# Two-layer decoder on one core: the ternary experts of the first layer in chunks of four tiles with fetched rows, their outputs added and normalised tile by tile inside the first cross attention

## The chip, the cores and the metric

One core of one Trainium2 chip runs the whole program. The metric is device time in microseconds, one launch from first to last instruction. Before the change three runs gave 2736.61, 2736.93 and 2737.83 us; the median is 2736.93 us.

## The reference, cut to what matters

The input x has 2048 tokens (16 tiles of 128) of 256 numbers. The decoder has two layers; each step adds a function of x to x and applies a layer norm. The first step of the first layer is the one that changes: a mixture of eight "bit" experts plus one shared expert.

```python
def _bitlinear(x, w, nw):               # both linear maps of an expert
    xn = _rmsnorm(x, nw, BIT_EPS)
    xq = _ste(_act_quant(xn), xn)       # per row: s = 127 / max|xn|; round(xn * s) / s
    wq = _ste(_weight_quant(w), w)      # per matrix: -1, 0, 1 times mean|w|
    return xq @ wq
def _mlp(x, wg, wd, ng, nd):            # 256 -> 2 x 128 -> 256
    g, u = jnp.split(_bitlinear(x, wg, ng), 2, axis=-1)
    return _bitlinear(jax.nn.silu(g) * u, wd, nd)
shared = _mlp(xf, sWg, sWd, sNg, sNd) * jax.nn.sigmoid(xf @ W_shared_gate)
probs = jax.nn.softmax(_rmsnorm(xf, gate_norm_w) @ W_gate)   # top 2 of 8 experts
# each expert takes its first C = 192 tokens; out = vmap(_mlp)(x[dispatch], ...)
# routed[token] += weight of the slot * out[slot]; then x + routed + shared, layer norm
```

After it comes a cross attention (called l0x here) with 16 heads of 128 and normalised q and k, then a layer norm, then an attention with a mixture of 16 experts, and the second layer.

## The kernel before

`program` (L2597) emits the steps one after another; each `nc.Block()` is a section in which the five engines run their own written-out instruction lists and meet at its end. SyncE (SP) issues plain DMAs; GpSimd (POOL) issues DMAs with row indices, and computes x ** -0.5 with `ALU.pow`.

`bit_moe` (L2092) is a row of blocks. The first quantises the weights. `turn_and_gate` turns the tokens and projects them to nine logits. The next block ranks the experts, counts, and gives each chosen token a slot, in small instructions each linked to the one before by `Linker`. `bit_units` (L2281) runs twice: first for the shared expert over 16 tiles, while POOL scatters each tile to its slots in HBM (`dispatch`), then over 16 half experts of 96 rows, loaded from `dispatch` and stored to `outputs`. A unit goes through square, scale, round, turn, product, silu, square, scale, round, turn, product, with two units in flight. The last blocks gather two rows per token from `outputs` (L2260), add them with their gates (L2268, L2271), take the row statistics and normalise all tiles (`layer_norm_all`, L1412).

`combine_weights` (L150) multiplies the value and output weights of the cross attention. `cross_attention` (L229) then takes 16 tiles of 4 head groups, s = 4i + g, software-pipelined over five steps: a step of one group scores, attends, turns and projects for different groups. The order of each engine in a step is the order of the code. POOL in a step: at g=1 `stage_x` copies the next tile for turning; at g=3 and g=0 it splits the context; then it computes the roots for q (L641) and for k (L646), which DVE's `maxima` and `scale_k` (L538) wait for; PE's `turn_qk` (L353) waits for `scale_k`.

The attention of the second layer (`rope_attention`, l1a, fetch=4) already adds four rows per token into X by DMA (L1191), copies the tile (L1201), takes its mean and variance, and normalises it (L1019) inside its own loop.

Of the kernel before, what the change touches and what calls it, by code (L numbers as in the profile page):

```python
# [18 lines left out]
P = 128  # L19
T = 16  # L20
# [55 lines left out]
L0X = Attn("l0x", False, True, True, 512, False, None, "norm")  # L76
# [72 lines left out]

def combine_weights(chip, L, sync):  # L150
# [78 lines left out]
def cross_attention(chip, L, prefetch):  # L229
# [36 lines left out]
    with nc.Block() as block:  # L266
# [142 lines left out]
        def _(act):  # L409
# [5 lines left out]

            def copy_pT(s):
# [49 lines left out]

            act.wait_ge(*loaded(n_loads))
# [9 lines left out]
        def _(dve):  # L477
# [74 lines left out]

            def once(i, g, on):
# [43 lines left out]
            nc.vector.memset(B.tick[:, 2:3], 0.0).then_inc(y_read.sem, 1)  # L597
            if qn:
# [8 lines left out]
        def _(pool):  # L607
            def stage_x(i):
                nc.gpsimd.tensor_copy(B.xs[:, :], X[:, i, :]).then_inc(x_staged.sem, 1)

# [17 lines left out]
            def step(i, g, on):  # L628
                s = i * N + g
                if on(0) and g == 1:  # L630
# [11 lines left out]
                if qn and on(0):  # L642
# [3 lines left out]
                    nc.gpsimd.tensor_tensor(B.stat_r[:, 0:4], B.stat_e[:, 0:4], chip.mhalf[:, 0:4], ALU.pow).then_inc(k_rs.sem, 1)  # L646
                if (on(6) and g == 1) or (on(5) and g == 0 and isinstance(i, int) and i == T + 1):
# [3 lines left out]
            stage_x(0)  # L651
            stage_cT(0)
            stage_c(0)
            steps(pool, step)
# [10 lines left out]
    else:  # L665
        made.update({coef: G})
    for signal, k in made.items():
        signal.passed(k)
# [1394 lines left out]
ROWS = CAP_BIT // 2  # L2063
ROUND = float(1.5 * 2 ** 23)
NW = E_BIT + 1


def bit_views(chip, area):
    v = Buffers()
    v.xT = area[:, 0:KT * T * P].rearrange("p (k n) -> p k n", k=KT)  # L2070
    v.acc = area[:, 0:T * D].rearrange("p (t d) -> p t d", t=T)
    at = T * D
    v.wg = area[:, at:at + NW * 512].rearrange("p (e k n) -> p e k n", e=NW, k=KT)
    v.wd = area[:, at + NW * 512:at + NW * 768].rearrange("p (e n) -> p e n", e=NW)
    v.rows = area[:, at:at + 16 * D].rearrange("p (s c d) -> p s c d", s=8, c=2)
    at += NW * 768
    v.nd = area[:, at:at + NW * F_BIT].rearrange("p (e n) -> p e n", e=NW)
# [3 lines left out]
    v.ng = chip.ng  # L2081
# [10 lines left out]
def bit_moe(chip, area, prefetch):  # L2092
# [3 lines left out]
    v = bit_views(chip, area)  # L2096
    E = E_BIT
    loaded = chip.loaded["l0a"]
    link_sem = chip.route
    abs_sum, w_clip, w_inv = B.small[:, 0:2 * NW], B.small[:, 32:32 + 2 * NW], B.small[:, 64:64 + 2 * NW]  # L2100
    wgate = B.wgate


    with nc.Block() as block:

        @block.sync
        def _(sp):
            sp.dma_start(v.ng[:, :, :], dram["l0a_ng"].partition_broadcast(P)).then_inc(loaded.sem, 16)
            sp.dma_start(v.nd, dram["l0a_nd"].partition_broadcast(P)).then_inc(loaded.sem, 16)
            prefetch(sp)  # L2110

        @block.vector
        def _(dve):
# [5 lines left out]
            for k in range(KT):  # L2119
                nc.vector.tensor_scalar(wgate[:, k, 0:E], wgate[:, k, 0:E], chip.vecs[:, 6 + k:7 + k], None, ALU.mult)  # L2120
# [6 lines left out]
            mats = [(v.wg[:, e, :, :].rearrange("p k n -> p (k n)"), v.wgq[:, e, :, :].rearrange("p k n -> p (k n)"), e)  # L2127
                    for e in range(NW)] + [(v.wd[:, e, :], v.wdq[:, e, :], NW + e) for e in range(NW)]
            for w, q, e in mats:
                last = nc.vector.tensor_scalar(w, w, w_inv[:, e:e + 1], -1.0, ALU.mult, ALU.max)  # L2130
            link(last)
            for w, q, e in mats:
# [4 lines left out]
        def _(pe):  # L2137
# [3 lines left out]
                             stop=True).then_inc(chip.placed.sem, 1)  # L2141

# [14 lines left out]
    chip.placed.passed(1)  # L2157
# [9 lines left out]
    place = B.place  # L2167
    with nc.Block() as block:

        @block.vector  # L2170
        def _(dve):
            link = Linker(dve, link_sem)
            bc = lambda a: a.unsqueeze(2).broadcast_to([P, T, E])
            dve.wait_ge(*chip.sq_all(T))
            link(nc.vector.tensor_scalar(B.vall[:, :], B.ssall[:, :], 1.0 / D, 1e-6, ALU.mult, ALU.add))
            dve.wait_ge(*chip.pow_done(1))
            dve.wait_ge(*chip.sigmoids(1))
            link(nc.vector.tensor_tensor(probs, probs, bc(B.rall[:, :]), ALU.mult))
            link(nc.vector.tensor_reduce(B.den[:, :], probs, AX.X, ALU.max))
            link(nc.vector.tensor_tensor(probs, probs, bc(B.den[:, :]), ALU.subtract))  # L2180
            dve.wait_ge(*chip.exp_done(1))
            link(nc.vector.tensor_reduce(B.den[:, :], probs, AX.X, ALU.add))
            link(nc.vector.reciprocal(B.rden[:, :], B.den[:, :]))
            link(nc.vector.tensor_tensor(probs, probs, bc(B.rden[:, :]), ALU.mult))
            top_k(chip, dve, link, probs, E, 2, lambda k: hot[k])
# [701 lines left out]
```

## Time and profile before

| what | value |
|---|---|
| median of three runs | 2736.93 us |
| the profiled execution | 2737.35 us, span 2735.6 us |
| PE busy | 2262.3 us, 83% |
| DVE busy | 1937.0 us, 71% |
| ACT busy | 1677.2 us, 61% |
| POOL busy | 875.2 us, 32% |
| mean granted TensorE clock | 0.909 |

The shares are averages over some twenty stages. The profile's second part cuts the span into 40 slices of 68 us; PE's tenths in the first five are 2, 2, 2, 1, 2 and then 9 for most of the rest; the granted clock's tenths begin 9, 5, 5, 5, 6. The stages before the first attention are read in windows below.

### The profile page before, as it was taken

How to read it: one execution, taken by the hardware profiler on the slowest of the kernel's cores; microseconds unless marked ns; L12 is line 12 of the kernel's file. 1: busy time of each engine (PE TensorE's matmuls, PEld its weight loads, DVE VectorE, ACT ScalarE, POOL GpSimd, SP SyncE). 2: the span in 40 equal slices, each digit the busy share in tenths (PEclk: the TensorE clock that was granted, in tenths of full speed). 3: DMA queues.
4: the chain of work that ended last, by engine and by line, in shares of the span. 5: the costliest groups of instructions: out<-in, count | busy, mean ns of one | idle time of the engine just before them, and what ended most of it. 6: DMA issues, size and time to landing. Idle time of an engine off the chain costs nothing. (4 is left out here: it accounts for less than half of the span.)

```text
span 2735.6 us, 53162 instructions
## 1 busy us (share of the span) xinstructions
PE 2262.3 (83%) x16090; PEld 1884.1 (69%) x16090; DVE 1937.0 (71%) x5241; ACT 1677.2 (61%) x5944; POOL 875.2 (32%) x1072
## 2 busy tenths in 40 slices
PE   2221299999969999999569994899999899999966
PEld 1010289999847777777349994688888789999844
DVE  3876578888857777777587773899999735555544
ACT  3222288888846666666327773788888745555521
POOL 0433334434322222222235552555554201111010
PEclk9555699999989999999769997999999989999988
DMA  5101300000000000000337783111111010000000
GB/s 211 48 19 50 122 5 4 6 6 4 4 1 1 0 0 0 0 0 0 113 121 252 250 251 113 17 19 19 17 19 15 0 39 6 6 6 6 2 0 31
DMA packets 64760, 122.00 MB, mean 45 GB/s; under 512 B 11085, under 2 KB 51312, under 8 KB 62520
## 3 DMA queue, kind: packets, MB, share of 16 engines
q0 software_dynamic: 23568, 63.85, 8.7%
q1 hardware_dynamic: 41128, 57.40, 6.1%
q8 instruction: 28, 0.46, 0.1%
q14 instruction: 36, 0.29, 0.0%
HBM read 99.65 MB, written 24.18 MB: 45 GB/s over the span
## 5 line engine op out<-in xcount | busy, mean ns | idle before, releaser
L903 ACT ACTIVATE p<-bank,nm 128x128 f32<-128x128 f32 x896 | 319.5, 387 | 73.3 <-DVE nm L1076 73.3
L1227 POOL TENSOR_TENSOR work<-work 128x512 f32<-128x512 f32 x128 | 162.4, 1268 | 519.0 <-DVE work L1056 519.0
L146 PE MATMUL bank<-weights_b_r,qko_r 128*128 128x256 f32 x1792 | 287.3, 289 | 0.0
L146 PEld LDWEIGHTS bank<-weights_b_r,qko_r 128*128 128x128 f32 x1792 | 241.0, 191 | 15.9 <-issue 15.3
L146 PE MATMUL bank<-weights_a_r,qko_r 128*128 128x256 f32 x1280 | 235.2, 307 | 1.4 <-DVE qko_r L1070 1.4
L146 PE MATMUL bank<-weights_a_r,xT_hi 128*128 128x512 f32 (+1 forms) x512 | 204.0, 398 | 9.3 <-DVE xT_lo L1004 4.0
L1076 DVE TENSOR_REDUCE nm<-bank 128x4 f32<-128x512 f32 x256 | 164.9, 686 | 62.7 <-PE bank L760 62.7
L903 ACT ACTIVATION_READ_ACCUMULATOR p<-bank,nm 128x1 f32 x896 | 203.7, 227 | 0.0
L146 PE MATMUL bank<-weights_b_r,xT_hi 128*128 128x256 f32 (+1 forms) x640 | 191.7, 337 | 2.2 <-ACT qko L892 2.2
L146 PEld LDWEIGHTS bank<-weights_a_r,qko_r 128*128 128x128 f32 x1280 | 179.8, 191 | 17.4 <-issue 15.3
L760 PEld LDWEIGHTS bank<-qko 64*128 64x128 f32 x2048 | 125.1, 188 | 53.7 <-issue 53.0
L1728 PE MATMUL bank<-weights_a_r,qko_r 128*128 128x256 f32 x1128 | 149.1, 289 | 11.8 <-DVE qko_r L1829 11.8
L1728 PEld LDWEIGHTS bank<-weights_a_r,qko_r 128*128 128x128 f32 x1128 | 139.4, 193 | 22.8 <-DVE qko_r L1829 16.8
L503 DVE TENSOR_TENSOR qko_r<-bank,qko_r 128x512 fp32r<-128x512 f32 x128 | 87.8, 686 | 90.2 <-ACT qko_r L424 90.0
L760 PE MATMUL bank<-qko 64*128 64x128 f32 x2048 | 149.7, 286 | 0.5 <-ACT qko L893 0.5
L883 ACT ACTIVATE qko_r<-bank 128x512 fp32r<-128x512 f32 x128 | 76.6, 598 | 115.8 <-PE bank L776 58.7
L641 POOL TENSOR_TENSOR rqs<-stat_e,mhalf 128x4 f32<-128x4 f32 x64 | 64.5, 1007 | 254.6 <-DVE stat_e L545 254.6
L146 PE MATMUL bank<-weights_a_r,xT_lo 128*128 128x512 f32 (+1 forms) x384 | 141.0, 367 | 0.0
L146 PEld LDWEIGHTS bank<-weights_b_r,xT_hi 128*128 128x128 f32 x640 | 116.7, 195 | 23.5 <-issue 12.7
L365 PE MATMUL bank<-work,weights_a 128*128 128x128 f32 x1024 | 128.5, 280 | 1.2 <-ACT qko L456 0.7
L365 PEld LDWEIGHTS bank<-work,weights_a 128*128 128x128 f32 x1024 | 123.2, 196 | 2.1 <-ACT qko L456 1.0
L146 PE MATMUL bank<-pT_r,ctx_r 128*128 128x512 f32 x384 | 120.2, 421 | 2.7 <-DVE pT_r L508 2.7
(447 smaller groups left out, 6711.6 us busy)
## 6 DMA issues: line engine op xcount, KB each, us to landing
moe_out<-work SPq DMA_DIRECT2D x47, 256.0 KB, 2.7
weights_b<-l0a_wg_in SPq DMA_DIRECT2D x1, 2304.0 KB, 10.6
X<-x_in SPq DMA_DIRECT2D x1, 2048.0 KB, 17.7
weights_a<-l0x_wq_in SPq DMA_DIRECT2D x1, 2048.0 KB, 12.0
weights_a<-l0x_wo_in SPq DMA_DIRECT2D x2, 1024.0 KB, 18.8
weights_b<-l0f_wq_in SPq DMA_DIRECT2D x1, 2048.0 KB, 7.8
weights_a<-l0f_wo_in SPq DMA_DIRECT2D x1, 2048.0 KB, 14.0
moe_rows<-X SPq DMA_DIRECT2D x4, 512.0 KB, 3.0
```

The costliest lines, as they stand in the source:

```text
L146: mm = nc.tensor.matmul(out, x, y, start=(first and n == 0), stop=(last and n == len(ops) - 1), **kw)
L365: mm = nc.tensor.matmul(PQ[:, b * P:(b + 1) * P], W["wq"].whole[:, t, c], B.xT32[:, t * P:(t + 1) * P], start=(t == 0), stop=(t == KT - 1))
L503: nc.vector.tensor_tensor(B.oT[1][:, g % 2, :], PO[:, :], B.oT[0][:, g % 2, :].bitcast(F32), ALU.subtract).then_inc(oT_ready.sem, 1)
L641: nc.gpsimd.tensor_tensor(B.rqs[:, (g - 1) % 2, :], B.stat_e[:, 4:8], chip.mhalf[:, 0:4], ALU.pow).then_inc(q_rs.sem, 1)
L760: mm = nc.tensor.matmul(PSs[a][:, b * P:(b + 1) * P], B.qT[lo:hi, h % 2, b * P:(b + 1) * P], B.kT[lo:hi, h % 2, k * P:(k + 1) * P], start= ...
L883: nc.scalar.activation(B.oT[0][:, (g - j) % 2, :], PO[:, :], ACT.Copy).then_inc(oT_high.sem, 1)
L903: e = nc.scalar.activation(p_buf(h, a)[:, b, :], PSs[a][:, b * P:(b + 1) * P], ACT.Exp, bias=B.nm[:, j:j + 1], accum_out=B.sums[:, h, j:j ...
L1076: nc.vector.tensor_reduce(B.nm[:, 4 * a:4 * a + 4], PSs[a][:, :].rearrange("p (b k) -> p b k", b=4), AX.X, ALU.max, negate=True).then_inc( ...
L1227: nc.gpsimd.tensor_tensor(B.qr[:, :], B.t1[:, :], B.t2[:, :], ALU.add).then_inc(q_roped.sem, 1)
L1728: mm = nc.tensor.matmul(banks[2 + 2 * b + m][:, h * 256:(h + 1) * 256], w[:, b, m, k, h * P:(h + 1) * P], x[:, b, k, :], start=(n == 0), s ...
```

## The change

The blocks of `bit_moe` after the weights become one block. The shared expert's 16 tiles are four chunks of four tiles; the 1536 slots are twelve tiles in three chunks, in which every third tile holds rows of two experts. Statistics and scales are taken for four tiles at once. The rows of the slots are read straight from the input x by token number; the token numbers come from one-hot matmuls, as in the later router. The slot outputs are multiplied by their gate before they are stored. The adding to X, the statistics and the normalising are moved into `cross_attention`: fetches of two rows per token with `compute_op=add`. POOL's steps there are written out in full instead of a hardware loop. The norm weights are loaded per slot.

```diff
-L0X = Attn("l0x", False, True, True, 512, False, None, "norm")
+L0X = Attn("l0x", False, True, True, 512, False, None, "norm", fetch=2)
+def fetch_outputs(chip, i, k):
+    fetched = chip.fetched[i % 2]
+    if k or i >= 2:
+        chip.nc.gpsimd.wait_ge(*fetched(16 * (i // 2 * 2 + k)))
+    chip.nc.gpsimd.indirect_dma_start(chip.X[:, i, :], None, chip.dram["outputs"],
+                                      bass.IndirectOffsetOnAxis(ap=chip.bufs.row[:, k, i:i + 1], axis=0),
+                                      compute_op=ALU.add).then_inc(fetched.sem, 16)
 def combine_weights(chip, L, sync):
...
+        if L.fetch:
+            @block.gpsimd
+            def _(pool):
+                for k in range(L.fetch):
+                    fetch_outputs(chip, 0, k)
+                    fetch_outputs(chip, 1, k)
 def cross_attention(chip, L, prefetch):
...
+                if L.fetch and on(0) and g == 1:      # ACT
+                    new_square(i + 1)
+                if L.fetch and on(0) and g == 1:      # DVE, in once()
+                    new_mean(i + 1)
+                if L.fetch and on(0) and g == 2:
+                    new_variance(i + 1)
+                if L.fetch and on(0) and g == 3:
+                    new_x(i + 1)
+            def stage_new(i):                         # POOL
+                if i < T:
+                    pool.wait_ge(*chip.fetched[i % 2](16 * L.fetch * (i // 2 + 1)))
+                if i:
+                    pool.wait_ge(*x_turned(i))
+                    pool.wait_ge(*chip.kept(i))
+                nc.gpsimd.tensor_copy(B.xs[:, :], X[:, i, :]).then_inc(chip.new_in.sem, 1)
+            def keep_x(i):
+                pool.wait_ge(*x_staged(i + 1))
+                nc.gpsimd.tensor_copy(X[:, i, :], B.xs[:, :]).then_inc(chip.kept.sem, 1)
...
+                if L.fetch and on(0):                 # POOL, first in a step
+                    if g == 0:
+                        stage_new(i + 1)
+                    if g == 3:
+                        new_rstd(i + 1)
+                    if g == 3:
+                        keep_x(i + 1)
...
+                if L.fetch and on(0) and g >= 2 and i + 2 < T:   # after the two roots
+                    fetch_outputs(chip, i + 2, g - 2)
 def bit_moe(chip, area, prefetch):
-    turn_and_gate(chip, X, v.xT, wgate, NW, raw, loaded, 32)
...
-    for shared in (True, False):
-        bit_units(chip, v, w_clip, shared)
...
-    layer_norm_all(chip, stats_made=True)
+            def weigh_x(c):                           # DVE; 128 x 1024
+                nc.vector.tensor_tensor(in_tiles(x_rows(c), D), x, w, ALU.mult).then_inc(prod.sem, 1)
+            def round_x(c):
+                for j in range(CH):
+                    x = x_rows(c)[:, j * D:(j + 1) * D]
+                    q = nc.vector.tensor_scalar(x, x, one(A, c, j), ROUND, ALU.mult, ALU.add)
...
+                for n in range(2 * T):                # DVE, slot_ids
+                    m = nc.vector.tensor_scalar(v.on_lane[:, n, :], chip.iota_b[:, :], smod[:, n:n + 1], None, ALU.is_equal)
...
+            weigh_x(0) ... round_x(0..3)              # DVE's order
+            probabilities(); hidden(0); places(); slot_ids(); hidden_stats(0); tokens()
+            chosen_gates(); gate_ids(); hidden(1); gates_by_slot(); hidden_stats(1)
+            round_hidden(0); output_rows(); hidden(2); hidden_stats(2); round_hidden(1); add_shared(0)
+            hidden(3); hidden_stats(3); round_hidden(2); add_shared(1)
+            weigh_x(4); largest_x(4); mean_square(4); round_hidden(3); x_scales(4, 5, 1); round_x(4)
+            add_shared(2); weigh_x(5); largest_x(5); mean_square(5); add_shared(3)
+            x_scales(5, 6, 2); round_x(5); weigh_x(6); largest_x(6); mean_square(6)
+            hidden(4); hidden_stats(4); x_scales(6, 7, 3); round_x(6); round_hidden(4)
+            hidden(5); hidden_stats(5); round_hidden(5); hidden(6); hidden_stats(6); round_hidden(6)
+            def fetch(s):                             # POOL
+                nc.gpsimd.indirect_dma_start(v.xin[:, s * D:(s + 1) * D], None, dram["x"].rearrange("t p d -> (t p) d"),
+                                             bass.IndirectOffsetOnAxis(ap=B.token_row[:, s:s + 1], axis=0)
+                                             ).then_inc(rows_in[s // CH].sem, 16)
```

The comments naming the engines and the lists that join calls with semicolons are added here; the code has one call a line. SP stores a chunk when ACT has scaled it: `sp.wait_ge(*written(c + 1))`, and the block ends when all three stores have landed.

## Rows read from the trace of the kernel before

**Rows 1.** Stretches: length, busy PE, PEld, DVE, ACT, POOL, clock, DMA share, GB/s
```profile
47.00:66.60 19.60, 14.96 (x64) 7.38 (x64) 0.17 (x1) 9.79 (x16) 2.81 (x1) 0.99 0.00 0
66.60:81.30 14.70, 1.11 (x16) 1.02 (x16) 11.35 (x78) 0.31 (x1) 0.36 (x2) 0.50 0.38 125
81.30:169.30 88.00, 21.92 (x96) 8.22 (x96) 70.39 (x336) 27.42 (x113) 50.74 (x64) 0.50 0.06 18
169.30:254.10 84.80, 21.87 (x96) 10.71 (x96) 66.35 (x320) 24.82 (x112) 17.05 (x32) 0.50 0.13 36
254.10:300.40 46.30, 0.00 (x0) 0.00 (x0) 25.26 (x64) 0.00 (x0) 30.35 (x32) 0.50 0.33 93
300.40:308.20 7.80, 0.00 (x0) 0.00 (x0) 2.93 (x10) 4.04 (x8) 2.94 (x1) 0.50 0.00 1
308.20:319.30 11.10, 9.07 (x32) 7.38 (x32) 5.53 (x8) 4.78 (x8) 0.00 (x0) 0.82 0.00 0
```
**Rows 2.** Waits, 81.3 to 169.3 us: total us, times, longest
```profile
PE bank L2409 <- DVE work L2459: 58.6, 16, 9.2
```
**Rows 3.** Gathers of the adding stage; then what DVE's L2268 waited for
```profile
L2260 POOL DMA_INDIRECT weights_b<-outputs,row x32: 942/946/1032, 256.9 to 295.8; - x32
...
  DMA weights_b<-outputs,row: 19.2, 16
```
**Rows 4.** DVE instructions by line or in time: durations of shapes the block uses
```profile
L1085 DVE TENSOR_TENSOR p<-p,rs x64: 1224/1224/1227, 803.3 to 1311.5; 128x1024 f32<-128x1024 f32 x64
...
L534 DVE TENSOR_TENSOR p<-p,rs 128x512 f32<-128x512 f32 x16 | 11.1, 692 | 0.5
...
93.71 0.72 DVE L2456 TENSOR_SCALAR work<-work,unit 128x256 f32<-128x256 f32 x2
...
162.99 0.29 DVE L2456 TENSOR_SCALAR work<-work,unit 128x128 f32<-128x128 f32 x1
...
L2478 DVE SCALAR_TENSOR_TENSOR hid<-bank,unit,sg 128x128 f32<-128x128 f32 (+1 forms) x32 | 11.2, 349 | 11.6 <-ACT sg L2381 11.1
...
L2497 DVE SCALAR_TENSOR_TENSOR weights_b<-bank,cg,X 128x256 f32 (+1 forms) x16 | 7.7, 482 | 1.5 <-PE bank L2429 1.1
...
L2452 DVE TENSOR_SCALAR unit<-unit 128x1 f32<-128x1 f32 (+1 forms) x64 | 10.9, 203 | 0.3
...
L1580 DVE TENSOR_SCALAR weights_a<-iota_b,slot_mod x64: 240/246/254, 1369.9 to 1403.5; 128x128 bf16<-128x128 bf16 x64
```
**Rows 5.** DVE in time: the last instruction of the routing to the one-hot
```profile
74.10 0.23 DVE L2189 CAST hot_b<-p 128x128 bf16<-128x128 f32 x1
```
**Rows 6.** ACT in time: a 1024-wide activation
```profile
319.30 1.06 ACT L256 ACTIVATE X_r<-weights_a 128x1024 fp32r<-128x1024 f32 x1 [1.33 <-PEq L175]
```
**Rows 7.** Attention l0x: four tiles as a stretch; then POOL, DVE, PE in time
```profile
400.00:503.40 103.40, 103.40 (x714) 94.32 (x713) 87.17 (x200) 90.98 (x253) 42.40 (x56) 1.00 0.02 5
...
441.73 1.01 POOL L641 TENSOR_TENSOR rqs<-stat_e,mhalf 128x4 f32<-128x4 f32 x1 [3.81 <-DVE stat_e L545]
...
417.92 0.69 DVE L538 TENSOR_TENSOR work<-bank,stat_r 128x512 f32<-128x512 f32 x1 [0.32 <-POOL stat_r L646]
...
419.51 0.60 PE L353 MATMUL bank<-ident,work 128*128 128x128 f32 x4
```
**Rows 8.** Attention l1a: fetches of its loop; one wait for them; its start
```profile
L1191 POOL DMA_INDIRECT X<-moe_out,slot_row x56: 1552/1574/2398, 1703.3 to 2104.2; - x56
...
1733.72 0.56 POOL L1201 COPY xs<-X 128x256 f32<-128x256 f32 x1 [2.32 <-DMA X<-moe_out,slot_row]
...
1691.17 0.39 POOL L1201 COPY xs<-X 128x256 f32<-128x256 f32 x1 [0.43 <-DMA X<-moe_out,slot_row]
...
1694.37 0.45 PE L742 MATMUL bank<-ident,xs 128*128 128x128 f32 x1 [30.61 <-DVE xs L1019]
```
**Rows 9.** Start of l1a in time: a DVE and a POOL instruction side by side
```profile
1700.75 2.03 DVE L726 SCALAR_TENSOR_TENSOR weights_b_r<-weights_b,weights_a_r 128x1024 fp32r<-128x1024 f32 x1
...
1701.65 1.44 POOL L1235 TENSOR_TENSOR work<-t1k,t2k 128x128 f32<-128x128 f32 x1
```

More of the change, by code:

```diff
@@ L649, in step @@
                     nc.gpsimd.tensor_tensor(B.rstd[:, 0:1], B.ve[:, 0:1], chip.mhalf[:, 0:1], ALU.pow).then_inc(ln_rstd.sem, 1)
[L651 to L654, printed above, removed]
+            if not L.fetch:
+                stage_x(0)
+                stage_cT(0)
+                stage_c(0)
+                steps(pool, step)
+            else:
+                stage_new(0)
+                new_rstd(0)
+                keep_x(0)
+                stage_cT(0)
+                stage_c(0)
+                for s in range(G + LAG):
+                    step(s // N, s % N, lambda k: 0 <= s - k < G)
     made = {
@@ L2170, in _ @@
         @block.vector
         def _(dve):
-            link = Linker(dve, link_sem)
+            link = Linker(dve, route)
             bc = lambda a: a.unsqueeze(2).broadcast_to([P, T, E])
[L2174 to L2178, printed above, removed]
@@ new lines, in output_rows, with gates_by_slot @@
+            def output_rows():
+                for c in range(2):
+                    link(nc.vector.tensor_scalar(B.none[:, :], place[:, c, :], 0.0, chip.spare[:, 0:1], ALU.is_equal, ALU.mult))
+                    link(nc.vector.scalar_tensor_tensor(out=B.rowf[:, c, :], in0=place[:, c, :], scalar=-1.0,
+                                                        in1=B.none[:, :], op0=ALU.add, op1=ALU.add))
+                nc.vector.tensor_copy(B.row[:, :, :], B.rowf[:, :, :])
+            def gates_by_slot():
+                dve.wait_ge(*inverted(2))
+                link(nc.vector.tensor_reduce(slot_gate, gate_ps.rearrange("p (v c) -> p c v", v=3), AX.X, ALU.add))
@@ new lines, in _ @@
+            dve.wait_ge(*loaded(32))
+            weigh_x(0)
+            weigh_x(1)
+            largest_x(0)
+            weigh_x(2)
+            largest_x(1)
+            weigh_x(3)
+            largest_x(2)
+            largest_x(3)
+            x_scales(0, SHARED, 0)
+            for c in range(SHARED):
+                round_x(c)
+            dve.wait_ge(*chip.logits(1))
+            probabilities()
+            hidden(0)
+            places()
+            slot_ids()
+            hidden_stats(0)
@@ new lines, in _ @@
+            tokens()
+            chosen_gates()
+            gate_ids()
+            hidden(1)
+            gates_by_slot()
+            hidden_stats(1)
+            round_hidden(0)
+            output_rows()
+            hidden(2)
+            hidden_stats(2)
+            round_hidden(1)
+            add_shared(0)
+            hidden(3)
+            hidden_stats(3)
+            round_hidden(2)
+            add_shared(1)
+            weigh_x(4)
+            largest_x(4)
+            mean_square(4)
@@ new lines, in hidden_root @@
+            def hidden_root(c):
+                pool.wait_ge(*ms2(c + 1))
+                nc.gpsimd.tensor_tensor(st(8 + RS, c), st(8 + MS, c), chip.mhalf[:, 0:CH], ALU.pow).then_inc(rs2.sem, 1)
+            pool.wait_ge(*tokens_made(1))
+            for s in range(4):
+                fetch(s)
+            hidden_root(0)
+            fetch(4)
+            fetch(5)
+            hidden_root(1)
+            for s in range(6, 10):
+                fetch(s)
+            hidden_root(2)
+            fetch(10)
@@ L2533, in prepare @@
+    for s in (prod, amax, quant, quantb, turned, copied, up, silu, hid, ss2, prod2, amax2, ms2, rs2, inv2, coef2, quant2,
+              quantb2, turned2, copied2, down, written):
+        s.passed(CHUNKS)
+    for s in rows_in:
+        s.passed(16 * CH)
 def prepare(chip, first_loads):
```

895 lines of the change are left out of this document (572 added, 323 removed).

## The prediction, made before the changed kernel was seen

> **What bounds the kernel now.** I read the stages first, as busy time per engine in stretches of the first 320 us [rows 1]. The change touches only the stretch from 47.2 us to the end of the first cross attention (l0x, near 760 us). Until 308.2 us that stretch is seven separate blocks, and in none of them does TensorE (PE) set the time: it is busy 15.0 of 19.6 us in the gate projection, but 21.9 of 88.0 and 21.9 of 84.8 us in the two passes over the experts, and 0 in the 46.3 us that add their outputs and the 7.8 us that normalise. In the two passes VectorE (DVE) is busy 70.4 and 66.4 us. The rest is the chain of one unit at a time: PE waited 58.6 us in 16 waits for DVE's rounded rows [rows 2]. Each unit is one tile (128 rows) or half an expert (96), and has 21 DVE instructions (336 in 16 units), about half of them on a single column, where the price is overhead. In the adding stage POOL's queue is the bound: 32 gathers of 0.95 us with 0.30 us between them, 1.25 x 32 = 40 us; DVE waited 19.2 us for them [rows 3].
>
> In the attention it is different: PE is busy 103.4 of 103.4 us and its clock is granted at 1.00 (2.4 GHz), while DVE is at 87.2, ACT at 91.0 and POOL at 42.4 us; four tiles pass in that stretch, 25.85 us each [rows 7]. What is put there is free until it makes PE wait.
>
> **What goes.** Everything between 47.2 and 308.2 us is replaced by one block. 261.0 us stand against the sum of that block.
>
> **The new block, along DVE.** DVE does most of the work, so I add up its instructions in the order written. Prices [rows 4]: 1.22 us for 128x1024 (a whole chunk of four tiles), 0.69 for 128x512, 0.36 for a rounding of 128x256 and 0.28 for 128x128 (0.72 us for two in a row), 0.35 for a hidden product, 0.48 for an add from PSUM, 0.20 for a column operation. These include a semaphore link or overlap by 0.08 us.
> - Weights, until 47.2 us: two extra column operations on DVE and two roots on POOL, hidden behind 18 weight roundings. 0.3 us, so DVE starts at 47.5.
> - Shared expert, first half: 4 products and 4 maxima of 128x1024 are 9.8; one set of scales for all four chunks 1.1; 16 roundings 5.8. That is 16.7, to 64.2. The logits were at 63.2 and run beside it on PE and ACT.
> - Routing to the one-hot: 66.6 to 74.3 before, hence 7.5 us after its first start [rows 5]. The POOL root ahead of it is gone (done in the weight block), but ACT now has two 1024-wide copies of 1.06 us [rows 6] and a table load ahead of the exponential; I charge 2.4 us. To 74.1.
> - Hidden product of chunk 0 (4 x 0.30 and one 0.69) 2.0; places 1.9 (the positions matmuls run beside the hidden product). To 78.0.
> - Slot ids: eight small ones 2.4, and 32 one-hots of 128 bf16 columns. In the later router 64 triples of such instructions took from 1369.9 to 1403.5, 0.53 a triple, 0.175 each: 5.6. To 86.0. Then statistics 0.85, a wait for 32 narrow matmuls and three small ones 2.3, gates 2.2, gate ids 2.1, hidden product 2.0, gates by slot 0.8: 10.2, to 96.2.
> - The rest without a wait: six hidden statistics 5.1; seven roundings of hidden chunks at 2.4 (five column operations, 4 x 0.28, one product) 16.8; output rows 1.0; five hidden products 10.0; 16 adds of the shared expert 7.6; three chunks of fetched rows, product, maximum and mean 7.7, scales 3.3, roundings 4.4. Together 55.9, to 152.1.
> - End: ACT rounding 0.6, turn 0.7, copy 0.6, product 1.3, four scalings 1.7, the store to landing 3.5: 8.4 us that nothing hides. 160.5.
> - Waits in the last three chunks: each hidden chunk needs squares on ACT, then a POOL root of 1.0 us, and only chunk 4 has other work to cover it. I take 8 us. If the cover is better it is 0; if DVE idles as in the pass of the shared expert (70.4 busy of 88.0), some 96 us of work become 120 and the waits are 16; at a worse share 30.
> The block ends at 168.5, and 308.2 - 168.5 = 139.7 us go. What is hidden: 12 fetches of tokens on POOL (1.25 each, 15 us, with their roots between them) from about 89 to 110, wanted by DVE only from 115; the bigger norm-weight load at 24 us lies beside the weight roundings; PE's products and turns, 2 x 21.9 us of busy time now at the granted 0.50 (1.2 GHz), which I expect to stay.
>
> **The attention.** Its start: four fetches with addition run beside the 11.1 us of weight products [rows 1] and take two landings of 3.9 in a row, about 8. Then the first tile is normalised before it is turned. In the later attention that does the same, the first copy started at 1691.17 and the turn at 1694.37, 3.2 us, where now it is 0.5: +2.7 us [rows 8].
> Each tile: DVE +1.2 us (sum, mean, variance, normalise), ACT +0.7 (a square with its sum), POOL two issues of 1.57, a root of 0.6 and one more copy [rows 8]. Per tile DVE has 25.85 - 21.8 = 4.1 us free and ACT 3.1, so no engine becomes the bound. The order does matter. POOL's two roots of a step (1.0 us each) feed DVE, and now stand behind the wait for the second fetch, issued right before it. Between the roots of g=3 and the next step POOL has 1.0 us of context work and 3.81 us idle [rows 7], 4.8 in all. It gets issue 1.6 + 0.15, landing 2.3, copy 0.4, context 1.0 = 5.45, and starts about 0.6 later, because at g=3 the fetch and the root delay DVE's normalisation and its division. So both roots are some 1.2 us late once per tile. DVE's scaling of k started at 417.92 and lasts 0.69; PE's turn of it began at 419.51 [rows 7]: slack 0.9, and 0.3 us reaches PE, plus something by ACT's exponentials. I take 0.5 a tile, 16 x 0.5 = 8; bounds are 0 and the whole lateness with the fetch at its longest, 2.0 a tile, 32.
>
> One rule speaks against the change. POOL and DVE: where DVE's two-input 128x1024 operation met a POOL addition, it took 2.03 instead of 1.22 us and the addition 1.44 [rows 9]; the longest fetch was 2.40 against 1.57 [rows 8]. The Trainium skill (SBUF — State Buffer, "SBUF: two separate sides") says the pair of ports that the two share is an exclusive lock, held for a whole instruction, and that descriptors written by GpSimd wait for it. By that rule each fetch beside DVE's two-input products would stretch; by the row it does so rarely, 1.57 being the middle of 56.
>
> **Sum.** 2737.35 (the profiled execution, 0.4 above the median) - 139.7 + 2.7 + 8 = 2608.4; against the median 2608.
>
> **Rivals.**
> 1. The block's chain isn't covered: DVE's order fits badly, and waits are 30 instead of 8 us. For: PE's 58.6 us of waits now. Against: chunks of four and three to four in flight. 2630.
> 2. POOL's wait is paid in full each tile, 2.0 us: 2608 - 8 + 32 = 2632. For: the 3.81 us of room is less than what comes. Against: it is only lacking by about 1 us.
> 3. Better: no waits in the block, no loss in the attention: 2592. For: the order looks interleaved by need.
> 4. Slower: the landing of the accumulated fetch stands ahead of POOL's roots, and every microsecond beyond the room goes into every tile. From a loss of (139.7 - 2.7)/16 = 8.6 us a tile it decides, a landing of some 12 us instead of 3.9. At 14 us: about 2780. Against: the later attention waits 2.3 us for it [rows 8] and has the same form.
> 5. It doesn't do what it says: the fused block takes about 250 instead of 121 us because ACT serialises it. Against: each chunk gives ACT at most seven passes of 1024 columns, 7 x 7 x 1.06 = 52 us [rows 6], and the gate projection 10 [rows 1]. 2737.
>
> **Numbers.** Forecast 0.62, rival 1 0.13, rival 2 0.13, rival 3 0.08, rival 4 0.03, rival 5 0.01. About 0.2% (5.5 us) is what a measurement tells from no change. Faster 0.96, same 0.01, slower 0.03. The range 2588 to 2648 takes in rivals 1 to 3 and most of rivals 1 and 2 together (2608 + 22 + 24 = 2654).
>
> **What would show it.** The first matmul of the weight products (L192 now, at 308.2) near 168.5. DVE near 100 us busy in the fused block, idle under 20. Tile period in the attention between 25.9 and 26.9 us, with POOL waiting about 2.3 us for a fetch once a tile. The rest of the kernel, from the end of that attention, as long as now. Wrong if the block ends after 190, if PE waits over 2 us a tile on roots, or if later stages move.

## The result, and the profile after

| | before | after |
|---|---|---|
| median of the runs | 2736.98 us (4 runs) | 2663.28 us (4 runs, 2662.48 to 2667.54) |
| ratio, 95% interval | | 0.973 (0.972 to 0.975) |
| the profiled execution | 2737.35 us, span 2735.6 us | 2663.86 us, span 2662.1 us |
| mean granted TensorE clock | 0.909 | 0.926 |

The change takes 73.7 us off; 128.6 us were predicted, and 2663 lies outside the predicted range of 2588 to 2648. Two large errors of opposite sign stand behind that. The fused block is 19 us better than its sum, and the attention loses some 86 us instead of 8.

First the page of the profile after: busy time, share of the span and instructions of PE, then PE and its clock in the 40 slices of 66.6 us.

```profile
PE 2276.4 (86%) x16018; PEld 1906.3 (72%) x16142; DVE 1862.9 (70%) x4831; ACT 1683.3 (63%) x5901; POOL 877.7 (33%) x1031
...
PE   2458888889699999997589984999999899999966
...
PEclk9569999999799999999689996999999999999988
```

The slow start is now two slices long instead of nearly five. But the slices after it, which are the attention, stand at 8 where the same work showed 9 before.

The windows say how much of each: length, busy PE, PEld, DVE, ACT, POOL, clock, DMA share, GB/s. The first seven rows cut the fused block where the prediction's terms do: first half of the shared expert, routing to the one-hot, hidden product with places, slot ids, up to the gates by slot, the rest, the end. Then come the weight products with the start of the attention, and four tiles of it.

```profile
47.52:61.89 14.37, 13.69 (x63) 7.07 (x63) 14.23 (x29) 8.94 (x21) 0.00 (x0) 1.00 0.00 1
61.89:71.14 9.25, 4.14 (x36) 3.07 (x35) 6.70 (x61) 8.26 (x13) 0.00 (x0) 0.64 0.25 87
71.14:74.50 3.36, 2.40 (x27) 2.01 (x25) 3.16 (x11) 2.72 (x13) 0.00 (x0) 0.50 0.00 0
74.50:82.00 7.50, 2.74 (x16) 1.95 (x16) 7.32 (x41) 3.49 (x7) 0.00 (x0) 0.73 0.00 1
82.00:90.32 8.32, 2.84 (x68) 2.48 (x69) 7.38 (x26) 0.80 (x5) 5.31 (x5) 0.50 0.20 56
90.32:140.28 49.96, 20.57 (x113) 9.80 (x111) 44.50 (x165) 30.16 (x107) 17.41 (x18) 0.53 0.11 33
140.28:149.14 8.86, 1.90 (x10) 0.74 (x10) 0.00 (x1) 4.10 (x10) 0.00 (x0) 0.50 0.35 118
...
149.10:163.10 14.00, 9.20 (x32) 7.49 (x32) 6.84 (x14) 6.78 (x12) 7.29 (x7) 0.85 0.42 68
399.80:527.30 127.50, 113.62 (x712) 100.93 (x712) 91.49 (x216) 94.59 (x260) 60.98 (x72) 0.92 0.07 12
```

The weight products start at 149.14 us; before they followed the stretch that ended at 308.2 [rows 1]. That is 159 us saved. In the attention four tiles take 127.5 us against 103.4 [rows 7]. PE is busy 10 us longer for nearly the same number of matmul records (712 and 714; its clock is 0.92 instead of 1.00) and idle for 13.9 us. A tile takes 32.0 us in the mean (31.2 to 33.0), 6.15 more than before; fourteen of the sixteen fetch, 14 x 6.15 = 86 us, and the last, behind which nothing is fetched any more, takes 26.6. The start of the next attention, taken as POOL's first root there, is 698.40 us against 767.75 before, so 69 us are left of the 159. The rest of the kernel is the same within some 4 us: 1967.6 us from the last root of this attention (694.44) to the end, 1969.9 before.

Why the attention is slow stands in the waits of the four tiles (engine, tile and line, what it waited for, us in total, times, longest):

```profile
DVE stat L575 <- ACT work L470: 13.0, 4, 3.3
PE bank L146 <- issue: 12.6, 4, 3.2
...
POOL xs L669 <- DMA X<-outputs,row: 8.9, 4, 2.3
...
DVE xs L592 <- POOL new_rstd L673: 4.6, 4, 1.2
```

The first row is the gap passed on: ACT's L470 squares the product for k, and DVE sums the squares. POOL waits once a tile for a landing, 2.3 us, and PE once a tile for 3.2 us. The two belong together, as the stretch in time around step g=0 of one tile shows (start, duration, engine, line; PE and POOL):

```profile
427.50 1.65 POOL L155 DMA_INDIRECT X<-outputs,row  x1 [0.18 <-issue]
...
429.03 0.66 PE L370 MATMUL bank<-ident,work 128*128 128x128 f32 x4 [0.51 <-DVE xT_lo L525]
431.44 0.39 POOL L669 COPY xs<-X 128x256 f32<-128x256 f32 x1 [2.30 <-DMA X<-outputs,row]
431.81 0.44 POOL L682 TENSOR_TENSOR ctx_r<-t1k,ones 128x128 fp32r<-128x128 f32 x1
432.33 0.45 POOL L684 TENSOR_TENSOR ctx_r<-t1k,ctx_r 128x128 fp32r<-128x128 f32 x1
432.74 1.04 POOL L716 TENSOR_TENSOR rqs<-stat_e,mhalf 128x4 f32<-128x4 f32 x1
432.88 1.34 PE L146 MATMUL bank<-weights_a_r,ctx_r 128*128 128x512 f32 x3 [3.20 <-issue]
434.02 0.63 PE L146 MATMUL bank<-X_r,xT_hi 128*128 128x512 f32 x1
```

POOL issues the second fetch of the new tile at the end of g=3, and the first thing in g=0 is the staging of that very tile, which waits for the landing. Behind it stands the split of the transposed context, L682 and L684, and PE's product for k reads that split. PE had finished at 429.69 and started 0.1 us after the split was done. After this gap its matmuls of 128x512 take 0.63 us where the same ones take 0.39 in the next step: the granted clock is down at 0.50. It isn't low for the same time in every tile: for 3.4 us of PE's work behind the gap that ends at 432.88, for 5.7 behind the one that ends at 400.19. At half the clock that costs about 1.7 and 2.8 us (an estimate from these two lengths), and these tiles are 31.6 and 32.7 us long.

Before the change, the split was done at 437.92 and PE wanted it at 439.30. The rows of the kernel before for the same place:

```profile
436.92 0.46 POOL L614 TENSOR_TENSOR ctx_r<-t1k,ones 128x128 fp32r<-128x128 f32 x1
437.46 0.46 POOL L616 TENSOR_TENSOR ctx_r<-t1k,ctx_r 128x128 fp32r<-128x128 f32 x1
...
439.30 0.93 PE L146 MATMUL bank<-weights_a_r,ctx_r 128*128 128x512 f32 x3
```

That is a slack of 1.4 us, and 4.5 us were put ahead of it (fetch 1.65 and 0.18, landing 2.30, copy 0.39): 3.1 us, the wait that PE shows. It could have been worked out from the trace of before.

### The profile page after: what moved, and what is told of

It is laid out like the page before. It is cut to its first block and busy times, and to the rows that moved or that the text cites. A ratio compares the mean times of both kernels' runs of the same rounds, so it can differ in the third digit from the quotient of the medians.

```text
span 2662.1 us, 51913 instructions
## 1 busy us (share of the span) xinstructions
PE 2276.4 (86%) x16018; PEld 1906.3 (72%) x16142; DVE 1862.9 (70%) x4831; ACT 1683.3 (63%) x5901; POOL 877.7 (33%) x1031
## 5 line engine op out<-in xcount | busy, mean ns | idle before, releaser
L146 PE MATMUL bank<-weights_a_r,xT_hi 128*128 128x512 f32 (+1 forms) x512 | 210.2, 410 | 9.3 <-DVE xT_lo L1093 4.0
L529 DVE TENSOR_TENSOR qko_r<-bank,qko_r 128x512 fp32r<-128x512 f32 x128 | 87.8, 686 | 91.3 <-ACT qko_r L446 91.2
L539 DVE TENSOR_REDUCE nmr<-bank 128x4 f32<-128x512 f32 x128 | 87.8, 686 | 53.7 <-PE bank L328 37.8
```

The costliest lines, as they stand in the source:

```text
L146: mm = nc.tensor.matmul(out, x, y, start=(first and n == 0), stop=(last and n == len(ops) - 1), **kw)
L529: nc.vector.tensor_tensor(B.oT[1][:, g % 2, :], PO[:, :], B.oT[0][:, g % 2, :].bitcast(F32), ALU.subtract).then_inc(oT_ready.sem, 1)
L539: nc.vector.tensor_reduce(B.nmr[:, 0:4], by_head(PS[:, :]), AX.X, ALU.max, negate=True).then_inc(nmax_raw.sem, 1)
```

## The experiments

There were twelve runs, of eleven kernels (e5_again repeats e5_fetch_g01); the last four have a section of their own. "Next stage" is the start of the following attention in the trace (767.75 us before, 698.40 after); it leaves out the scatter of later stages, some 3 us. The tile period is the usual distance between two stagings.

| kernel | median us | next stage | tile period |
|---|---|---|---|
| after | 2663.3 | 698.4 | 32.0 (mean; 31.2 to 33.0) |
| e1_fetch_early | 2603.4 | 633.0 | 27.34 |
| e2_ctx_first | 2609.6 | 641.1 | 27.9 |
| e3_no_fetch | 2580.0 | 611.3 | 25.86 |
| e4_filler | 2644.2 | 673.8 | 30.1 |
| e5_fetch_g01 | 2586.2 | 618.7 | 26.18 |
| e6_split_first_g13 | 2602.4 | 635.3 | 27.4 |
| e7_normalise_late | 2593.9 | 625.4 | 26.74 |
| e8_block_alone | 2578.0 | 609.4 | 25.87 |

### e1_fetch_early: the landing gets a step of time

```diff
-                if L.fetch and on(0) and g >= 2 and i + 2 < T:
-                    fetch_outputs(chip, i + 2, g - 2)
+                if L.fetch and on(0) and g in (1, 2) and i + 2 < T:
+                    fetch_outputs(chip, i + 2, g - 1)
```

> The changed kernel with one edit: the two fetches of tile i+2 are issued in steps g=1 and g=2 of tile i instead of g=2 and g=3. Theory A (the landing of the second fetch, issued right ahead of the staging of the same tile, stands in POOL's queue before the split of the transposed context, and PE waits for that split): the wait of 2.3 us goes in each of the 14 tiles that fetch, PE's idle time of 3.2 us with it, and the clock stays at 1.00. Tile period 25.9 us, 14 x 6.2 = 87 us back: 2577 us (2571 to 2584). Theory B (the fetches cost by being there: 2 x 1.65 us of POOL per tile, and DVE slowed beside them): only the landing comes back, at most 14 x 2.3 = 32 us: 2631 us or more.

Measured: 2603.4 us (2602.2 to 2604.8), 60 us back, twice what theory B allowed and 27 us short of theory A. The wait for the landing and PE's wait for the split are gone and the clock is at 1.00, so theory A holds for the larger part. But each tile is 1.5 us longer than the 25.85 of before. Four tiles of e1_fetch_early as a window:

```profile
394.02:503.40 109.38, 105.59 (x715) 94.61 (x714) 90.89 (x216) 94.19 (x260) 61.53 (x74) 1.00 0.09 14
```

And PE's only wait in 140 us of its loop:

```profile
PE bank L370 <- DVE xT_lo L525: 4.7, 5, 1.0
```

PE waits 1.0 us a tile for DVE, which is late since g=3, as this stretch shows:

```profile
414.23 1.63 POOL L155 DMA_INDIRECT X<-outputs,row  x1 [0.18 <-issue]
...
415.27 1.21 POOL L673 TENSOR_TENSOR new_rstd<-new_ve,mhalf 128x1 f32<-128x1 f32 x1
...
416.52 0.41 DVE L592 TENSOR_SCALAR xs<-xs,new_mean,new_rstd 128x256 f32<-128x256 f32 x1 [1.15 <-POOL new_rstd L673]
416.84 0.17 DVE L551 RECIPROCAL rs<-sums 128x4 f32<-128x4 f32 x1
```

The root of the new tile now stands right behind the fetch of g=2, DVE's normalisation waits 1.15 us for it, and the division of the step is queued behind the normalisation. The same wait is in the kernel after (4.6 us in four tiles, above).

### e2_ctx_first: the split ahead of the wait

```diff
                 if L.fetch and on(0):
-                    if g == 0:
-                        stage_new(i + 1)
...
                     stage_cT(i)
+                if L.fetch and on(0) and g == 0:
+                    stage_new(i + 1)
```

> The changed kernel with one edit: at g=0 POOL splits the transposed context first and only then waits for the landing and stages the new tile; fetches stay at g=2 and g=3, both roots of the step still stand behind the landing. Theory A (PE waits for the split): its product of k can start 2.6 us earlier, some 0.5 us after its last work; the roots, ready by about 2.0 and 3.0 us after the landing, are then just in time. Period 26.3 us, 2583 us (2575 to 2605). Theory P, as predicted blind (the roots behind the landing are what reaches PE, the split is not): next to nothing comes back, 2655 us or more.

Measured: 2609.6 us (2609.4 to 2610.2). 54 us come back although the roots still stand behind the wait for the landing. Theory P, the one I had predicted from, falls: PE was waiting for the split. (The first root does start 0.8 us earlier than in the kernel after, 4.4 instead of 5.2 us behind the start of the fetch, since the split now runs while the rows are under way; that PE doesn't wait for it is seen in the rows, here and in e6_split_first_g13.) The time is still 4 us outside what A gave, and the rows show why (POOL and PE, and one product of DVE):

```profile
397.79 1.65 POOL L155 DMA_INDIRECT X<-outputs,row  x1 [0.18 <-issue]
...
398.88 1.07 POOL L682 TENSOR_TENSOR ctx_r<-t1k,ones 128x128 fp32r<-128x128 f32 x1
...
399.92 0.69 DVE L560 TENSOR_TENSOR p<-p,rs 128x512 f32<-128x512 f32 x1
...
400.02 0.90 POOL L684 TENSOR_TENSOR ctx_r<-t1k,ctx_r 128x128 fp32r<-128x128 f32 x1
...
401.02 0.94 PE L146 MATMUL bank<-weights_a_r,ctx_r 128*128 128x512 f32 x3 [1.04 <-issue]
401.70 0.39 POOL L669 COPY xs<-X 128x256 f32<-128x256 f32 x1 [0.78 <-DMA X<-outputs,row]
```

The fetch of g=3 now stands ahead of the split. L682 seems to take 1.07 us instead of 0.46, but its record begins 0.56 us before the fetch's own ends (397.79 + 1.65 = 399.44) and it is done 0.51 us after that. L684 really takes longer, 0.90 instead of 0.46 us, beside DVE's product L560, which reads `p` and `rs`. By these rows PE's wait of 1.04 us is made of these 0.44 us and, for the rest, of the fetch in front.

### e3_no_fetch: the same loop without the fetches

```diff
-                if L.fetch and on(0) and g >= 2 and i + 2 < T:
-                    fetch_outputs(chip, i + 2, g - 2)
```

> The changed kernel without the fetches inside the loop: for tiles 2 to 15 the experts' outputs are not added (that part of the computation is left out), everything else stays, the normalisation tile by tile too. Theory A: all of the loss hangs on the order of issue and staging, so this gives what e1_fetch_early gives, 2575 us, within 3 us of it. Theory B: it is faster than e1_fetch_early by what the fetches cost wherever they stand, 14 x 1 us or more, and only it reaches 2577 us. If the added instructions of the normalisation cost anything, the tile period is above the 25.85 us of the kernel before.

The waits for these fetches are left out with them. Measured: 2580.0 us (2577.9 to 2584.9). Four tiles take what they took before, within 0.1 us; in e3_no_fetch:

```profile
383.57:486.99 103.42, 103.42 (x714) 94.29 (x713) 91.37 (x216) 92.79 (x261) 47.29 (x65) 1.00 0.02 5
```

DVE works 91.4 instead of 87.2 us and ACT 92.8 instead of 91.0, and PE doesn't notice: the normalisation in the loop costs nothing. So the whole loss hangs on the fetches and the waits for them. That this kernel is 23 us faster than e1_fetch_early contradicts what A expected and left open whether the rest was the price of a fetch (theory B) or once more its place.

### e4_filler: what the clock costs

```diff
+                    if g == 0 and on(1) and on(4):
+                        pe.wait_ge(*k_ready(s))
+                        for _ in range(14):
+                            nc.tensor.matmul(PK[:, :], B.xT[0][:, 0:P], W["wk"].hi[:, 0:512], start=True, stop=True)
                     if g == 0:
                         pe.wait_ge(*cT_staged(i + 1))
```

> The changed kernel with one addition: at g=0 of each tile from the second on, PE runs 14 matmuls of 128x512 into the bank of k, overwritten afterwards, before it waits for the split context. At 2.4 GHz they take 14 x 0.23 = 3.2 us, as long as the wait. Theory C (of the 6.2 us a tile, about 3.7 are idle time and the rest is PE's work at 1.2 GHz for some 7 us after it): the granted clock stays near 1.00 through the step, and 14 x 2.5 = 35 us come back, 2628 us (2615 to 2640), less if PE reaches the filler later than its own wait. Rival D (the lower clock costs nothing, since PE waits for other engines in that step anyway, or it falls all the same): 2660 us or more.

Measured: 2644.2 us (2642.5 to 2644.7), 19 us back by the medians and 25 us by the start of the next stage. The filler covers the gap and the clock holds. In e4_filler, PE in time, and one tile as a window:

```profile
444.16 3.46 PE L389 MATMUL bank<-weights_a_r,xT_hi 128*128 128x512 f32 x14
...
447.63 0.97 PE L146 MATMUL bank<-weights_a_r,ctx_r 128*128 128x512 f32 x3
```

```profile
446.20:476.30 30.10, 29.55 (x194) 26.09 (x193) 23.01 (x55) 23.66 (x65) 15.41 (x19) 1.00 0.07 13
```

With the wait unchanged and useless work in it, a tile is 1.9 us shorter. So of the 6.15 us a tile 1.9 is the lower clock behind the gap, where I had expected 2.5: I had taken PE's work at the lower clock as some 7 us in each tile, and it is 3 to 6. The rest is the wait for the split (3.2), PE's wait for DVE (0.5, the L370 row of the kernel after) and half a microsecond that I can't place.

### e5_fetch_g01: both fetches out of the way

```diff
-                if L.fetch and on(0) and g >= 2 and i + 2 < T:
-                    fetch_outputs(chip, i + 2, g - 2)
+                if L.fetch and on(0) and g < 2 and i + 2 < T:
+                    fetch_outputs(chip, i + 2, g)
```

> The changed kernel with its fetches in steps g=0 and g=1 (behind the roots of the step), so that one whole step lies between the second fetch and POOL's root of the new tile at g=3, and two and a half before the next staging. Theory E (what e1_fetch_early kept losing, 1.5 us a tile, is DVE's normalisation of the new tile at g=3: it waits for a root that stands behind the fetch of g=2): tile period 25.9 us, 2580 us (2575 to 2585), the time of e3_no_fetch. Rival B (each fetch costs something wherever it stands): tile period 27.3 us as in e1_fetch_early, 2603 us.

Measured: 2586.2 us (2584.3 to 2588.0), and 2584.5 on a second occasion (below). Period 26.18: of the 1.5 us that e1_fetch_early kept losing, 1.2 are back. Theory E holds; theory B is left with at most 0.3 us a tile. PE's matmuls wait for nothing any more; what is left shows in the waits of its weight loads, once a tile before the scores (L328), and in e3_no_fetch there is none:

```profile
PEld bank L328 <- issue: 1.0, 4, 0.3
```

What it waits for, the profile doesn't name. Four tiles of e5_fetch_g01:

```profile
387.43:492.14 104.71, 104.64 (x714) 94.29 (x713) 90.60 (x216) 93.63 (x261) 61.57 (x73) 1.00 0.09 15
```

POOL's 61.6 us are the same as in the kernel after (61.0 in its four tiles), fetches included. Only their place has changed, and it is worth 77 us. This kernel leaves nothing out and beats both: 0.945 of before (0.943 to 0.946), 0.971 of after.

### e6_split_first_g13 and e7_normalise_late: single causes

e6_split_first_g13 is e2_ctx_first with its fetches at g=1 and g=3:

```diff
-                if L.fetch and on(0) and g >= 2 and i + 2 < T:
-                    fetch_outputs(chip, i + 2, g - 2)
+                if L.fetch and on(0) and g in (1, 3) and i + 2 < T:
+                    fetch_outputs(chip, i + 2, g // 2)
```

> e2_ctx_first with its first fetch at g=1 instead of g=2; the second stays at g=3, so its landing still stands ahead of both roots of the next step, and only of these. This measures the one term that was predicted for the attention, the lateness of the roots: 0.5 us a tile. Theory A: period 26.4 us, 2580 + 14 x 0.5 = 2587 us (2580 to 2594). If the lateness of the roots reaches PE in full, as the rival in the prediction had it, 2.0 us a tile: 2608 us, no better than e2_ctx_first.

Measured: 2602.4 us (2600.2 to 2604.8), period 27.4. Neither number was met in the way it was meant. A step of it in time, POOL and PE:

```profile
424.25 0.95 POOL L684 TENSOR_TENSOR ctx_r<-t1k,ctx_r 128x128 fp32r<-128x128 f32 x1
...
425.30 0.93 PE L146 MATMUL bank<-weights_a_r,ctx_r 128*128 128x512 f32 x3 [1.07 <-issue]
425.78 0.40 POOL L669 COPY xs<-X 128x256 f32<-128x256 f32 x1 [0.58 <-DMA X<-outputs,row]
...
426.37 1.04 POOL L716 TENSOR_TENSOR rqs<-stat_e,mhalf 128x4 f32<-128x4 f32 x1 [0.20 <-DVE stat_e L571]
...
427.88 1.01 POOL L721 TENSOR_TENSOR stat_r<-stat_e,mhalf 128x4 f32<-128x4 f32 x1 [0.47 <-DVE stat_e L577]
```

Both roots wait for DVE here, 0.20 and 0.47 us, and not for the landing ahead of them: the lateness of the roots, my one term for the loop, doesn't exist in this order. What PE waits for, 1.07 us, is again the split behind the fetch of g=3, its second half taking 0.95 us, beside L560 once more.

e7_normalise_late is e1_fetch_early with `new_x(i + 1)` at g=3 called behind `divide(s, i, g)`:

```diff
-                if L.fetch and on(0) and g == 3:
-                    new_x(i + 1)
...
                         divide(s, i, g)
+                    if L.fetch and on(0) and g == 3:
+                        new_x(i + 1)
```

> e1_fetch_early (fetches at g=1 and g=2) with DVE's normalisation of the new tile at g=3 moved behind the division of that step. Theory E: the root still comes 1.2 us late, but DVE divides first and nothing waits behind it; PE turns the new tile only at the end of g=3. Period 25.9 us, 2581 us (2576 to 2588). Rival F (it is POOL's own roots of g=3, shifted by the fetch and the root of the new tile, that make PE late): as e1_fetch_early, 2603 us.

Measured: 2593.9 us (2590.0 to 2594.2), period 26.74: 0.6 of the 1.5 us, between the two theories. The division is no longer blocked, but PE still waits 0.4 us a tile for DVE's `xT_lo` in the next step. Blocking the division was one part of the harm, the late root itself the other. That part the edit has even made worse: the product L560 of the division now runs beside the root, whose record is 1.57 us in 12 of 14 tiles where it was 1.21 in e1_fetch_early, and DVE's normalisation still waits 0.45 us for it.

### e8_block_alone: what the fused block is worth

```diff
-L0X = Attn("l0x", False, True, True, 512, False, None, "norm", fetch=2)
+L0X = Attn("l0x", False, True, True, 512, False, None, "norm")
```

> The fused block of the changed kernel, with the attention as it was before: no fetches, no normalisation of the new tiles (the experts' outputs are left unadded and the first layer norm is left out). It measures the block's share of the change. From the starts of the weight products, 308.27 before and 149.14 after, 159 us: 2737 - 159 = 2578 us (2574 to 2583). By the prediction's sum of the block it would be 2737 - 140 = 2597 us. Against e5_fetch_g01 it gives the price of normalising tile by tile: 2 to 4 us by the start of the attention (2.4 us), 0 in the loop.

Measured: 2578.0 us (2575.9 to 2581.7), the 159 us of the block to the microsecond. Against e5_fetch_g01 the new parts of the attention cost 8 us by the medians and 9 by the next stage: 2.4 us is its later start (the first turn of a tile stood at 319.86 before and at 163.13 after, 156.7 us saved where the block gave 159.1), 14 x 0.3 us is the period, and 1.9 us lie between its end and the first root of the next stage, where POOL waits 3.4 us instead of 1.5 (in e3_no_fetch it is 1.5 too; I haven't followed that further).

### Four more kernels: what sets the block

> e5_fetch_g01 once more, as the base of the three that follow: 2586 us (2583 to 2589).

> e5_fetch_g01 with DVE's normalisation of the new tile behind the division of g=3, as in e7_normalise_late. If the last 0.32 us of a tile (26.18 against 25.86 us) are DVE's wait for the root of the new tile, they go: 14 x 0.3 = 4 us, 2582 us. If they come from elsewhere: 2586 us, no change.

> e5_fetch_g01 with the maximum over a chunk of rows (128x1024) taken twice in the fused block, 7 more DVE instructions of 1.22 us that nothing uses; in a row they start 1.14 us apart, 8.0 us in all. If DVE's order of instructions sets the block's time from end to end, as the prediction's sum assumed: 2586 + 8 = 2594 us. If ACT, PE or the fetches of tokens set it in part: less, 2586 us at the extreme.

> e5_fetch_g01 with the squares of the hidden rows taken twice on ACT in the fused block, 28 more activations of 128x124, about 1.2 us for each of the 7 chunks, 8.2 us in all. If DVE sets the block, ACT's addition is hidden in the four shared chunks and reaches DVE only in the last two or three, where DVE waits 0.8 us for these very squares: 2.4 to 3.6 us, 2589 us. If ACT were the bound: 2594 us.

The edits of the last two, in the fused block:

```diff
+                nc.vector.tensor_reduce(B.hid[:, 0, CH * c:CH * c + CH], in_tiles(x_rows(c), D), AX.X, ALU.max,
+                                        apply_absolute_value=True)
                 nc.vector.tensor_reduce(st(AM, c), in_tiles(x_rows(c), D), AX.X, ALU.max,
...
+                for j in range(CH):
+                    nc.scalar.activation((B.hid, B.sg)[j // 2][:, j % 2, 0:P - 4], v.hid[:, c % 2, j * F_BIT:(j + 1) * F_BIT - 4],
+                                         ACT.Square, accum_out=B.sg[:, 1, P - 4 + j:P - 3 + j])
```

Measured: e5_again 2584.5 us (2580.8 to 2589.7), e9_both 2588.5 (2584.5 to 2590.6), e10_dve_more 2595.5 (2592.6 to 2596.7), e11_act_more 2591.5 (2588.0 to 2594.7). e9_both gains nothing: the last 0.3 us a tile are not DVE's wait for the root. The wait of the weight loads at L328 is in this kernel too; its cause stays open.

For the other two the totals scatter by as much as the effect, so I take the block's length in the trace, from DVE's first product to the first weight product: 101.6 us in the kernel after, 110.5 in e10_dve_more (47.68 to 158.21) and 108.4 in e11_act_more (47.00 to 155.38); in the eleven traces without such an addition it is 101.4 to 102.8. Seven instructions added to DVE, 8.0 us of them, cost 7.7 to 9.1 us: DVE has next to no slack at these seven places, which lie from the block's start to its last chunk. ACT's addition was to be hidden in the shared chunks, and it isn't: 5.6 to 7.0 of its 8.2 us show. In e11_act_more:

```profile
DVE weights_b L2687 <- ACT weights_b L2418: 8.0, 6, 2.0
```

In the kernel after the same wait (L2684 for ACT's squares) is 1.6 us in two times. DVE waits for the squares of a chunk straight after its maximum, in each chunk, so ACT has next to no slack there, though it is busy only 58 of the block's 101.6 us. The block is one chain that runs through DVE and, for the squares, through ACT; adding up DVE alone gives its length only while these squares are on time.

## Why the prediction was wrong

**The block's start and cover: right.** DVE started at 47.52 (47.5 predicted). The token fetches and the larger load are hidden, as was said, and PE's work too, though its clock didn't stay at 0.50 throughout: it was 1.00 in the first 14.4 us. DVE sets the length, by e10_dve_more, but ACT's squares have next to no slack beside it, by e11_act_more, and that wasn't in the prediction.

**The block's sum: 121.0 us predicted from 47.5, 101.6 measured, too high in nearly every term.** In order: 16.7 against 14.4; routing 9.9 against 9.25; 3.9 against 3.4; slot ids 8.0 against 7.5; 10.2 against 8.3; the rest with its waits 63.9 against 50.0; the end 8.4 against 8.9. Two things are behind it. The waits in the last chunks were taken as 8 us and are 3.8 (0.81 and 1.12 us, then 0.77 and 1.12). And my prices were durations, "including a link or overlap by 0.08". In the trace after, instructions that don't wait for each other start before the last one ends: 16 roundings of 128x256 take 4.29 us, 0.27 each, where I charged 0.36 [rows 4]; the seven steps of a hidden rounding with its 5 column operations take 1.9 us and not 2.4. The mean duration of one stays near the price charged, as DVE's rows of the stretch from 90.3 to 140.3 us show (busy time, mean ns of one):

```profile
L2706 DVE TENSOR_SCALAR weights_b<-weights_b 128x128 f32<-128x128 f32 x28 | 6.2, 296 | 0.2
...
L2662 DVE TENSOR_SCALAR weights_b<-weights_b 128x256 f32<-128x256 f32 x12 | 3.4, 349 | 0.1
```

28 x 296 ns would be 8.3 us; they occupied 6.2. The busy time divided by the count, 0.22 and 0.28 us, is the price for a row of them.

**The attention's start: +2.7 us predicted, 2.4 measured.**

**"Each tile: no engine becomes the bound": right.** e3_no_fetch, with all the added work of DVE and ACT, has the period of before.

**"I take 0.5 a tile, bounds 0 and 2.0": the step that failed.** 6.15 us a tile, 14 times. I had POOL's queue right (issue 1.65, landing 3.8 to 4.0 us from the issue, 3.9 predicted, the wait 2.3), and followed only its last items, the roots. The split of the context stands between the staging and the roots. I counted it as 1.0 us of length and didn't ask who waits for it. It has 1.4 us of slack and got 4.5 us put ahead of it; the roots, for which I gave a slack, wait for DVE in e6_split_first_g13. The upper bound was therefore not one: it priced the wrong consumer. Two things came on top that I had not put in at all. A gap in PE brings its clock down, worth 1.9 us by e4_filler. And the fetch in front of the new tile's root holds up DVE's normalisation: it is what e1_fetch_early kept losing, and 1.2 of those 1.5 us came back when the fetch was moved.

The Trainium skill says of this clock (TensorE: Matmul & The Clock Gate, "Part 1: The HAM clock gate (the "warmup" mystery)") that it follows how busy PE has been recently. The trace agrees: 0.50 behind the 3.2 us gap, 1.00 through the whole step in e4_filler.

**The rule that spoke against the change** did no harm where the prediction looked for it. The 28 fetches of the loop took 1.63 to 1.65 us each, 27 of them beside DVE's products L564 and L529; but these read one of their two inputs from `bank`, in PSUM, and no fetch of the loop lay beside L560, whose inputs both lie in SBUF. So nothing here shows what such a product does to a fetch. What L560 met was POOL's computing, and that did stretch (last section).

**The rivals.** The rival "POOL's wait is paid in full", 2632 us, had the right place and a third of the price. The slower one, a loss of 8.6 us in each of 16 tiles, was nearer than its 3%: 6.15 us in 14 tiles is 86 of the 137 us that it needed. Its other condition, a landing of 12 us, was not needed for that.

**Why the sign held all the same:** 159 us from the block are more than 86. That the time isn't further off is luck in part: with the 139.7 us that the block's sum gave it would have been some 2683.

## What to carry to other kernels

When a wait is put into an in-order queue, list every instruction behind it with its consumer and slack, not only those that the step is about; the first one behind the wait is the likeliest to hurt. A transfer that is awaited by its own issuing queue belongs at least a step ahead of the wait, and behind, not in front of, what another engine needs next: the same two fetches cost 6.2, 1.5 or 0.3 us a tile by their place alone. Where an engine's idle time lowers its clock, a gap costs more than its length, here 3.2 and 1.9 us. For a row of independent small instructions take busy time over count, not the mean duration.

## What the runs showed of the hardware that I had not expected

Records on POOL overlap behind an indexed DMA, and a mean duration then misleads. These are the roots of the new tile (128x1), first in the kernel after, where 14 of 15 follow a fetch:

```profile
L673 POOL TENSOR_TENSOR new_rstd<-new_ve,mhalf 128x1 f32<-128x1 f32 x15 | 17.1, 1139 | 1.5 <-DVE new_ve L587 1.5
```

and then in e5_again, where none does:

```profile
L673 POOL TENSOR_TENSOR new_rstd<-new_ve,mhalf 128x1 f32<-128x1 f32 x17 | 9.3, 549 | 1.6 <-DVE new_ve L587 1.6
```

The root seems to take twice as long. But in the rows of e1_fetch_early above it starts 1.04 us after the fetch, whose record lasts 1.63, and is done 0.62 us after that record's end, about the time that it takes alone. The fetch costs POOL its 1.65 us; an extra price for the instruction behind it isn't shown.

What goes with a really longer POOL instruction is DVE's product L560 (128x512, both inputs in SBUF), when it is already running. In e3_no_fetch, where nothing is fetched in the loop, the second half of a split takes 0.79 us in each of its 15 times at g=3, and 0.46 at g=0, where L529, with one input in PSUM, runs beside it. The first half, begun before L560, keeps its 0.46 us, and there L560 takes 0.83 instead of 0.69:

```profile
404.96 0.46 POOL L682 TENSOR_TENSOR ctx_r<-t2k,ones 128x128 fp32r<-128x128 f32 x1
405.15 0.83 DVE L560 TENSOR_TENSOR p<-p,rs 128x512 f32<-128x512 f32 x1
405.51 0.79 POOL L684 TENSOR_TENSOR ctx_r<-t2k,ctx_r 128x128 fp32r<-128x128 f32 x1
```

In e2_ctx_first and e6_split_first_g13 the second half takes 0.90 to 0.98 us in the same company. So a new order on POOL also changes what its instructions run beside. Spans on POOL are rough, but what waits for them moves with them (PE by 1.04 us). What happens inside the engines, no run here shows.

PE's clock stayed at 1.00 in e2_ctx_first and e6_split_first_g13 through a gap of about 1.1 us in each tile, and fell to 0.50 behind the 3.2 us gap of the kernel after.
